# Moving small operations of the top-k selection and the norms from VectorE and GpSimd to ScalarE, in a fused cross-attention and feed-forward kernel

## The edit

- The negated maximum of a tile (`negm`, the bias of the exponential) is written by ACT, from a negated root `rs0n` that ACT writes once per batch entry, and no longer by DVE.
- The product of the inverted sum with the text mask (`w4`) is written by ACT in a step `winv`; DVE keeps the sum (`wsum`) and the reciprocal (`winv`).
- The masks are turned into numbers by ACT in two operations; DVE did it in eight. The host repeats the vision mask for the heads.
- `norm1` of all entries goes from DVE to ACT. `norm3` and `norm4` were on POOL for three entries each and on DVE for one; now ACT has `norm3/0` to `norm3/2`, `norm4/0` and `norm4/1`, DVE has `norm3/3` and `norm4/2`, POOL has `norm4/3`.
- `mixi/3` goes from DVE to POOL; `mixr` stays at three entries on DVE and one on POOL (entry 2 and no longer 3); `x1/1` goes from DVE to POOL and `x1/2` from POOL to DVE.
- A tile's selection is no longer one step `score` on DVE but steps `round0` to `round3`, `wsum` and `winv`, so that other steps, and rounds of two tiles, can stand between them.
- The lists of all four engines are in a new order.

```diff
...
 ORDER = {
...
     "act": """
-        s_kgen0 s_cols s_qlag s_plag rs0/0 s_trig rs0/1 s_m0 s_pexp score0/0 s_psin0 norm0/0 s_qsin s_psin1 score1/0
-        s_vw s_qexp score2/0 rs0/2 score3/0 score0/1 vw/0 attnT/0 s_cw1 score1/1 s_kern1 s_kern3 vw/1 s_t1
-        film_pre/0 score2/1 dft/0 s_freq s_wup score3/1 rs1/0 score0/2 s_cwup lift1/0 s_t2 score1/2 vw/2 ffn_up0/0
-        attnT/1 ffn_up1/0 score2/2 k1/0 norm0/1 rs2/0 s_wdn film_pre/1 vw/3 rs3/0 dft/1 rs0/3 score3/2 lift3/0
-        fold_up0/0 score0/3 fold_up1/0 k1/1 rs1/1 rs4/0 s_moe lift4/0 lift1/1 k1/2 attnT/2 q/0 score1/3 ffn_up0/1
...
+        s_kgen0 s_qlag s_plag s_masks s_cols rs0/0 s_m0 s_psin0 s_trig score0/0 s_qsin score1/0 s_pexp score2/0
+        s_moe winv0/0 s_t1 s_qexp winv1/0 score3/0 winv2/0 rs0/1 s_vw score0/1 s_psin1 norm0/0 winv3/0 score1/1
+        attnT/0 vw/0 rs0/2 score2/1 s_kern1 s_kern3 film_pre/0 dft/0 winv0/1 norm0/1 s_freq score3/1 score0/2 s_cw1
+        winv1/1 score1/2 rs0/3 s_wup winv2/1 winv3/1 rs1/0 norm1/0 s_t2 attnT/1 lift1/0 score2/2 vw/1 ffn_up0/0
+        ffn_up1/0 norm0/2 winv0/2 k1/0 rs2/0 film_pre/1 score3/2 dft/1 s_wdn rs3/0 winv1/2 norm3/0 s_cwup score0/3
+        lift3/0 winv2/2 fold_up0/0 fold_up1/0 score1/3 winv3/2 vw/2 rs1/1 norm1/1 attnT/2 lift1/1 ffn_up0/1
+        ffn_up1/1 rs4/0 score2/3 norm4/0 lift4/0 rs2/1 q/0 vw/3 winv0/3 k1/1 score3/3 dft/2 rs3/1 norm3/1 film_pre/2
...
     "dve": """
-        s_kgen0 s_consts s_wq stat0/0 s_qarg s_masks s_k0 stat0/1 s_parg0 nmr0/0 s_parg1 score0/0 s_coef s_edge
-        s_pc0 score1/0 s_pc1 s_pc2 s_pc3 score2/0 stat0/2 s_w1 score3/0 score0/1 weigh3/0 s_qc score1/1 s_kern1
-        film_in/0 s_kern3 score2/1 score3/1 mixr/0 score0/2 film_out/0 nmr0/1 film_add/0 s_bup stat1/0 weigh3/1
-        norm1/0 score1/2 score2/2 ffn_down/0 stat2/0 nmr0/2 norm2/0 film_in/1 stat0/3 stat3/0 score3/2 mixr/1
-        score0/3 film_out/1 weigh3/2 film_add/1 fold_down/0 stat1/1 stat4/0 s_v1 norm1/1 score1/3 scoreA0/0
-        scoreA1/0 scoreA2/0 film_in/2 s_misc scoreA3/0 ffn_down/1 stat2/1 norm2/1 maxT/0 x1/1 stat3/1 norm3/1 nmr0/3
...
+        s_kgen0 s_wq stat0/0 s_qarg s_consts s_k0 stat0/1 s_parg0 s_parg1 round0_0/0 round0_1/0 round1_0/0
+        round2_0/0 round1_1/0 stat0/2 round3_0/0 nmr0/0 round2_1/0 round0_2/0 round3_1/0 round0_3/0 wsum0/0
+        round1_2/0 s_coef winv0/0 stat0/3 wsum1/0 round2_2/0 round1_3/0 round3_2/0 winv1/0 round2_3/0 s_pc0
+        round0_0/1 round3_3/0 round0_1/1 round1_0/1 wsum2/0 round2_0/1 winv2/0 s_w1 round3_0/1 round1_1/1 wsum3/0
+        round0_2/1 s_qc s_pc1 winv3/0 round2_1/1 wsum0/1 s_pc2 winv0/1 round3_1/1 s_kern1 round1_2/1 s_pc3 film_in/0
+        s_kern3 round2_2/1 round0_3/1 nmr0/1 round3_2/1 round1_3/1 round0_0/2 wsum1/1 round2_3/1 wsum2/1 round3_3/1
+        round1_0/2 winv1/1 mixr/0 round0_1/2 winv2/1 round2_0/2 round3_0/2 s_bup wsum3/1 round1_1/2 film_out/0
+        winv3/1 film_add/0 nmr0/2 stat1/0 round2_1/2 round0_2/2 wsum0/2 s_edge round3_1/2 round1_2/2 winv0/2
...
     "pool": """
-        s_row s_ufly pick0/0 s_coef weigh0/0 pick1/0 s_qal weigh1/0 pick2/0 s_udense s_film pick3/0 weigh2/0
-        weigh3/0 pick0/1 s_dfly pick1/1 weigh0/1 pick2/1 film_pre/0 mixi/0 weigh1/1 s_dhigh pick3/1 weigh2/1 pick0/2
-        weigh3/1 s_dlow pick1/2 s_rows k1/0 weigh0/2 weigh1/2 x_bias/0 gain/0 x1/0 pick2/2 norm3/0 mixi/1 film_pre/1
-        weigh2/2 pick3/2 s_v1 weigh3/2 pick0/3 norm4/0 x_bias/1 pick1/3 weigh0/3 gain/1 mixi/2 film_pre/2 weigh1/3
-        k1/1 pick2/3 k1/2 x_bias/2 norm4/1 weigh2/3 pick3/3 weigh3/3 x_bias/3 gain/2 x1/2 film_pre/3 norm3/2 mixr/3
-        k1/3 norm4/2 gate0/0 gate1/0 gain/3 norm3/3 gate0/1 gate1/1 gate0/2 gate1/2 gate0/3 gate1/3
+        s_row s_ufly s_udense pick0/0 pick1/0 s_coef weigh0/0 weigh1/0 pick2/0 pick3/0 s_qal weigh2/0 s_film pick0/1
+        weigh3/0 s_dfly pick1/1 weigh0/1 film_pre/0 pick2/1 mixi/0 weigh1/1 pick3/1 s_dhigh weigh2/1 pick0/2
+        weigh3/1 s_rows pick1/2 s_dlow x_bias/0 weigh0/2 gain/0 x1/0 pick2/2 mixi/1 weigh1/2 film_pre/1 pick3/2
+        weigh2/2 weigh3/2 x_bias/1 s_v1 pick0/3 k1/0 pick1/3 gain/1 x1/1 mixi/2 mixr/2 film_pre/2 weigh0/3 k1/1
+        weigh1/3 pick2/3 k1/2 pick3/3 weigh2/3 weigh3/3 x_bias/2 gain/2 film_pre/3 mixi/3 x_bias/3 gate0/0 gate1/0
+        gain/3 norm4/3 gate0/1 k1/3 gate1/1 gate0/2 gate1/2 gate0/3 gate1/3
...
                     linked(a(rs0[:, b, 1, :], mv[:, 0, b, :, 1], ACT.Ln, bias=cst[:, 1:2], scale=1.0 + EPS))
                     settle()
                     a(rs0[:, b, :, :], rs0[:, b, :, :], ACT.Exp, scale=-0.5).then_inc(rs_done, 1)
+                    act.wait_ge(rs_done, ROOTED.index((step, b)) + 1)
+                    linked(a(rs0n[:, b, :], rs0[:, b, 0, :], ACT.Copy, scale=-1.0))
+                    settle()
                 elif step.startswith("rs"):
                     act.wait_ge(measured, MEASURED.index((f"stat{tile}", b)) + 1)
                     linked(a(rs[:, tile, b, :], mv[:, tile, b, :, 1], ACT.Ln, bias=cst[:, 0:1]))
...
                     last.then_inc(s["z_ready"], 1)
                     for t in range(NT):
                         last = a(XG[:, b, t, :], X[:, b, t, :], ACT.Identity, scale=rs0[:, b, 0, t:t + 1], bias=nmr[:, b, 0, t:t + 1])
+                    last.then_inc(norms["act"], 1)
+                elif step in ("norm1", "norm3", "norm4"):
+                    act.wait_ge(rs_done, ROOTED.index((f"rs{tile}", b)) + 1)
+                    src = XG if tile == 1 else X
+                    for t in range(NT):
+                        last = a(HN[:, b, t, :], src[:, b, t, :], ACT.Copy, scale=rs[:, tile, b, t:t + 1])
                     last.then_inc(norms["act"], 1)
                 elif step.startswith("lift"):
                     act.wait_ge(lift_ready, LIFTED.index((step, b)) + 1)
...
                     settle()
                     a(RSUM[:, :], RSUM[:, :], ACT.Exp, scale=-1.0).then_inc(s["sums_inverted"], 1)
                 elif step.startswith("score"):
-                    act.wait_ge(s["negmax_ready"], g + 1)
+                    act.wait_ge(s["first_round"], 2 * H0 * g + H0)
+                    linked(a(negm[:, g % 2, :], V8[:, g % 2, :, 0, 0], ACT.Copy, scale=rs0n[:, b, tile:tile + 1]))
                     if g >= 2:
                         act.wait_ge(s["selected"], g - 1)
+                    settle()
+                    act.wait_ge(s["first_round"], 2 * H0 * (g + 1))
                     for h in range(H0):
                         last = a(E0[:, g % 2, h, :], bank(step, b)[:, SK * h:SK * h + SK], ACT.Exp,
                                  bias=negm[:, g % 2, h:h + 1], scale=rs0[:, b, 0, tile:tile + 1])
                     last.then_inc(s["exps_done"], 1)
+                elif step.startswith("winv"):
+                    act.wait_ge(s["inverted"], g + 1)
+                    if g == 0:
+                        act.wait_ge(s["mask_ready"], 1)
+                    if g >= 2:
+                        act.wait_ge(s["attn_summed"], g - 1)
+                    a(w4[:, g % 2, :], sm[:, g % 2, 1, :], ACT.Copy, scale=tm4[:, g:g + 1]).then_inc(s["weights_ready"], 1)
                 elif step == "attnT":
                     act.wait_ge(s["attnT_ready"], b + 1)
                     if b >= 2:
...
                 elif step == "s_cols":
                     act.wait_ge(loaded["small"], 16)
                     a(tanhs[:, :], packs["small"][0][:, SMALL["gx0"][0]:SMALL["gf1"][1]], ACT.Tanh).then_inc(s["tanh_ready"], 1)
+                elif step == "s_masks":
+                    act.wait_ge(masks_loaded, 64)
+                    a(tm4[:, :], tmask8[:, :], ACT.Copy, scale=1.0 / H0)
+                    act.wait_ge(s["film_ready"], 1)
+                    a(maskrow[0:1, :, :].rearrange("p b k -> p (b k)"), vmask8[:, :], ACT.Copy, scale=-MASKED, bias=MASKED)\
+                        .then_inc(s["mask_ready"], 1)
                 elif step == "s_m0":
                     for i in range(B):
                         act.wait_ge(s["m0_ready"], i + 1)
...
 
             def settle(back=0):
                 dve.wait_ge(s["dve_link"], link[0] - back)
-
-            def weigh(i, g):
-
-                if i == 0:
-                    pass
-                elif i == 1:
-                    dve.wait_ge(s["selected"], g + 1)
-                    linked(nc.vector.tensor_reduce(sm[:, 0, :], sel[:, g % 2, :, :], AX.X, ALU.add))
-                elif i == 2:
-                    settle()
-                    linked(nc.vector.reciprocal(sm[:, 1, :], sm[:, 0, :]))
-                else:
-                    settle()
-                    ts(w4[:, g % 2, :], sm[:, 1, :], tm4[:, g:g + 1], None, ALU.mult).then_inc(s["weights_ready"], 1)
 
             for step, b in SCHEDULE["dve"]:
                 tile = int(step[-1]) if step[-1].isdigit() else 0
...
                     chain(tt(mxr[:, :, :, :], mx1[:, b % 2, :, :, :], hi, ALU.subtract))
                     chain(nc.vector.tensor_copy(mid, mxr[:, :, :, :]))
```

(113 more changed lines are left out.)

58 lines of the change are left out of this document (22 added, 36 removed).

## The computation

```python
def _L0_xattn_ref(x_text, x_vision, text_mask, vision_mask, ...):
    Q = (x_text @ Wq).reshape(Bb, Tt, H, DH)              # H = 4 heads, DH = 32
    K = (x_vision @ Wk).reshape(Bb, Gg, H, DH)            # Gg = 77
    scores = jnp.einsum('bthd,bghd->bhtg', Q, K) / np.sqrt(DH).astype(np.float32)
    scores = jnp.where(vision_mask[:, None, None, :], scores, -jnp.inf)
    topv, topi = jax.lax.top_k(scores, K_TOP)             # K_TOP = 32
    probs = jax.nn.softmax(topv, axis=-1)
    attn = jnp.zeros_like(scores).at[bi, hi, ti, topi].set(probs)
    attn_mean = attn.mean(axis=1)
    V = x_vision @ Wv
    c_t = jnp.einsum('btg,bgd->btd', attn_mean, V) * text_mask[..., None]
    x = layernorm(x_text, g_norm_in, b_norm_in)
    scale_in, shift_in = jnp.split(c_t @ W_film_in + b_film_in, 2, axis=-1)
    x = x * (1.0 + mod_gate * scale_in) + mod_gate * shift_in
    y = s4d(x, log_dt, A_re, A_im, C_re, C_im, D_skip)    # long convolution along the 512 tokens
    scale_out, shift_out = jnp.split(c_t @ W_film_out + b_film_out, 2, axis=-1)
    y = y * (1.0 + mod_gate * scale_out) + mod_gate * shift_out
    xt = x_text + y
    h = layernorm(xt, g_ffn, b_ffn)
    xt = xt + jax.nn.gelu(h @ W1 + b1, approximate=False) @ W2 + b2
    return layernorm(xt, g_norm_out, b_norm_out)

x = x + jnp.tanh(g_xattn[0]) * _L0_xattn_ref(_layernorm(x), ctx_768, mask_BxS_bf1, mask_BxS2_bf1, ...)
x = x + jnp.tanh(g_ffn[0])   * _L0_ffn_ref(_layernorm(x), ...)     # 512-wide butterfly MLP
x = x + jnp.tanh(g_xattn[1]) * _L1_xattn_ref(_layernorm(x), ctx_768, ...)   # 16 heads, full softmax
x = x + jnp.tanh(g_ffn[1])   * _L1_ffn_ref(_layernorm(x), ...)     # 8 experts, top 2
```

## Baseline

| what | value |
|---|---|
| time, median of 3 runs | 362.0 us (360.42 to 362.31) |
| profiled execution, its own time | 359.27 us |
| its span | 357.4 us |
| PE busy | 269.9 us (76%) |
| DVE busy | 283.1 us (79%) |
| ACT busy | 217.0 us (61%) |
| POOL busy | 195.2 us (55%) |
| chain of waits, by engine | PE 43%, DVE 30%, POOL 16%, ACT 2% |

### Its profile

How to read it: one execution, slowest core, us unless ns; L and a number is a source line. 1 busy time by engine, 2 the same in 40 slices (tenths; PEclk the granted TensorE clock), 3 DMA queues, 4 the chain that set the end, 5 groups by cost and what they waited for, 6 DMA issues and landing times.

```text
span 357.4 us, 6314 instructions
## 1 busy us (share of the span) xinstructions
PE 269.9 (76%) x1858; PEld 176.5 (49%) x1858; DVE 283.1 (79%) x1402; ACT 217.0 (61%) x472; POOL 195.2 (55%) x271
## 2 busy tenths in 40 slices
PE   1272000039999898859997899999899999999984
PEld 0241000017958677437577364776553662764463
DVE  4799998999999999998897998499671853287161
ACT  5999942108520495734573597646977775678551
POOL 3499999988699668994333627548404012020201
PEclk9987555558996999889999899999999998999999
DMA  7991000000000000000000000000000000000011
GB/s 245 383 373 49 1 1 0 1 0 4 3 1 3 0 2 2 1 0 0 3 0 3 0 1 2 0 3 0 2 1 3 0 3 0 2 29 2 0 32 60
DMA packets 6713, 10.82 MB, mean 30 GB/s; under 512 B 660, under 2 KB 4884, under 8 KB 6422
## 3 DMA queue, kind: packets, MB, share of 16 engines
q1 hardware_dynamic: 6678, 10.41, 8.3%
HBM read 9.36 MB, written 1.05 MB: 29 GB/s over the span
## 4 chain that ended last, share of the span: by engine, by line
PE 43%; DVE 30%; POOL 16%; issue 3%; DMA 3%; ACT 2%; SPq 1%; POOLq 0%; ACTq 0%; DVEq 0%
PE bank L446 40%; DVE R L1153 8%; DVE V L1144 5%; DMA X<-in_x 3%; DVE MT L1047 2%; POOL arena L1428 2%; POOL bt L1428 2%; POOL k0bd L1428 2%; POOL MT L1428 2%; DVE arena L1047 2%; PE bank L468 2%; POOL sel L1538 1%; DVE st L1093 1%; POOL sel L1428 1%; POOL HN L1485 1%
## 5 line engine op out<-in xcount | busy, mean ns | idle before, releaser
L782 ACT ACT_TABLE_LOAD x37 | 47.5, 1283 | 4.3 <-DMA pack_kgen<-in_kgen 3.7
L1153 DVE MATCH_REPLACE8 R<-V,R 128x77 f32<-128x77 f32 x192 | 40.4, 220 | 0.0
L509 PE MATMUL bank<-pack_first,ASUM 128*77 128x128 f32 x16 | 2.9, 314 | 48.7 <-POOL ASUM L1428 48.7
L788 ACT ACTIVATE arena<-bank 128x512 f32<-128x512 f32 (+2 forms) x67 | 34.8, 598 | 8.1 <-PE bank L446 5.3
L446 PE MATMUL bank<-arena,pack_dft 128*128 128x256 f32 x128 | 34.0, 426 | 5.9 <-DVE arena L1047 4.7
L446 PEld LDWEIGHTS bank<-arena,pack_dft 128*128 128x128 f32 x128 | 27.0, 215 | 13.4 <-DVE arena L1047 6.0
L1428 POOL TENSOR_TENSOR pack_bfly<-pack_bfly,bt 128x512 f32<-128x512 f32 x8 | 8.3, 1049 | 44.8 <-DVE pack_bfly L1047 30.2
L788 ACT ACTIVATE E<-bank,negm,rs 128x77 f32<-128x77 f32 x64 | 21.3, 416 | 18.3 <-DVE negm L1052 18.3
L788 ACT ACTIVATE rs<-mv,cst 128x4 f32<-128x4 f32 x28 | 7.9, 295 | 40.3 <-DVE mv L1096 40.2
L1144 DVE MAX8 V<-R 128x8 f32<-128x77 f32 x192 | 31.1, 222 | 0.0
L509 PEld LDWEIGHTS bank<-pack_first,ASUM 128*77 128x77 f32 x16 | 2.2, 170 | 49.8 <-POOL ASUM L1428 49.6
(11 more groups left out here) (226 smaller groups left out, 809.1 us busy)
## 6 DMA issues: line engine op xcount, KB each, us to landing
pack_bfly<-in_bfly SPq DMA_DIRECT2D x1, 2420.0 KB, 11.6
pack_dft<-in_dft SPq DMA_DIRECT2D x1, 1536.0 KB, 15.4
LO<-in_xT SPq DMA_DIRECT2D x4, 256.0 KB, 11.6
X<-in_x SPq DMA_DIRECT2D x4, 256.0 KB, 11.3
out_x<-X SPq DMA_DIRECT2D x4, 256.0 KB, 2.3
pack_ffn<-in_ffn SPq DMA_DIRECT2D x1, 512.0 KB, 15.9
pack_moe<-in_moe SPq DMA_DIRECT2D x1, 452.0 KB, 7.5
pack_film<-in_film SPq DMA_DIRECT2D x1, 432.0 KB, 6.2
```

Of the source, the lines that this page charges most:

```text
L509: last = nc.tensor.transpose(o[0:SK, P * t:P * t + P], ASUM[:, b % 2, t, :], I)
L782: nc.scalar.add_instruction(mybir.InstLoadActFuncSet(name=nc.get_next_instruction_name(), act_func_set_id=need, ins=[], outs=[]))
L788: return nc.scalar.activation(out, in_, func, **kw)
L1153: nc.vector.match_replace(R8[:, g % 2, r % 2, h, :], V8[:, g % 2, h, r, :], src, NEG)\
```

## On the chip

New time over old: 0.958, so faster.

| | before | after |
|---|---|---|
| time, median | 362.1 us (360.42 to 362.31, 4 runs) | 346.0 us (344.81 to 349.68, 4 runs) |
| ratio | | 0.958, 95% interval 0.951 to 0.966 |
| span of the profiled execution | 357.4 us | 344.0 us |
| PE busy and idle in it | 269.9 and 87.5 us | 273.5 and 70.5 us |
| DVE busy | 283.1 us | 261.5 us |

The change saves about 16 us. PE's idle time (the span less PE's busy time) falls by 17.0 us and its busy time rises by 3.6 us, which makes the 13.4 us between the two spans.

A forecast was written before the change was run, and what follows sets the result against it. DVE was taken to set the pace from 60 to 150 us, with POOL the next limit and PE dense later. 8 us from DVE and 1 us from faster norms, 9 us in all, gave 362 - 9 = 353 us, range 343 to 362.

The forecast's parts named there:

- the largest term: In the selection: two thirds of the 12 us taken off DVE where it sets the pace reach the end, 8 us.
- 15.7 us taken off DVE: Whole kernel: negated maxima 6.9 us, mask products 3.9 us and norm1 4.9 us leave DVE for ACT.
- 12 us were put where DVE was to set the pace: About three quarters of the 15.7 us lies in the stretch that DVE bounds; the rest comes later.
- the negated maxima and the mask products: In the selection: small operations moved from DVE to ACT, counted as 6.9 us and 3.9 us off DVE.
- POOL's 2.7 us of slack: From 60 to 90 us: POOL, the next limit, has little slack, so not all 12 us reach the end.
- PE's own pace: Later in the kernel: once PE is dense, its own work sets the rate, so not all 12 us reach the end.
- norm1, the other 4.9 us of DVE time: norm1 leaves DVE for ACT, 4.9 us; for the last entries it comes after the stretch that DVE bounds.
- 1 us for faster norms ahead of PE: Later in the kernel: norms moved off POOL to ACT run faster ahead of PE and save 1 us.
- The rival: PE or DVE waits on ACT's longer queue by more than DVE gives back: 366 us; chance of slower 0.11.

## Afterwards

### Why the prediction was right in its sign and range, and wrong in its reasons

The forecast was 353 us in a range of 343 to 362 us; the kernel takes 346.0 us against 362.1 us before, ratio 0.958 (0.951 to 0.966). The direction and the range held. The sum behind them did not, so that they held was luck: the largest term is worth nothing that can be measured, and the gain came from where the sum had 1 us.

**The main cause of the gain is that norm3 and norm4 run on ACT inside the new order of the lists.** With these norms alone put back on POOL and DVE the kernel takes 357.2 us, so 11 of the 16 us hang on them. The traces show the way. PE is all but full from 150 us on in the kernel after. With the norms back it waits 6.3 us for POOL's norms (1.5 us for ACT's in the kernel after) and 3.7 us for second-attention maxima that stand on DVE behind a norm. That norm takes DVE 3.42 us while POOL is running, and takes ACT 1.28 us. At this wait the granted clock falls from 1.00 to 0.50, and PE needs 5.9 us more for the same matmuls in the whole. Step by step against the kernel after, the one norm on DVE costs 7.4 us and POOL's norms some 6 us. Its place in DVE's list was the experiment's choice, so how much of the 11 us belongs to moving norms as such, and how much to that place, stays open.

**The step that was wrong: of 15.7 us taken off DVE, 12 us were put where DVE was to set the pace, and two thirds of them, 8 us, were to reach the end.** 10.8 of the 15.7 us were the negated maxima and the mask products, and they are worth nothing that shows: given back to DVE in the new kernel they cost nothing (347.1 us), and left out of the kernel before, with no work put elsewhere, they gain nothing (361.4 us, ratio 1.002, 0.998 to 1.006). Three things were misread. The durations were added up, but they overlap with other operations: without these 10.8 us DVE was busy for only 4.6 us less. A full DVE was taken for the bound from 60 to 150 us, but in the kernel before PE waits for the selection only until 77.6 us, and from 90 to 150 us it is idle for 5.6 us in all, so most of the 8 us had nothing to come back from. The rows of the kernel before show it (length, then busy us and instructions of PE, PEld, DVE, ACT, POOL, then PE's clock):

```profile
...
90.00:120.00 30.00, 28.70 (x157) 23.04 (x156) 29.14 (x170) 7.15 (x17) 25.07 (x31) 0.89 0.01 2
120.00:150.00 30.00, 25.74 (x150) 19.27 (x149) 29.32 (x203) 23.33 (x54) 22.61 (x31) 0.97 0.00 1
...
```

And at the start POOL was busy for 27 of 30 us as well: with DVE relieved, PE got the first entry 0.36 us earlier. The forecast named POOL's 2.7 us of slack and PE's own pace and still counted 8 us.

**norm1, the other 4.9 us of DVE time, is worth nothing either.** Back on DVE the kernel takes 345.5 us.

**The term that was far too small: 1 us for faster norms ahead of PE.** It was sized by the operations' durations. That was the wrong measure: with every norm3 and norm4 on ACT done twice, so that an entry takes the 2.4 us that POOL took, the kernel takes 347.2 us. What counted was the list in which a norm stood, behind or ahead of other work, and what ran beside it. On DVE it is no better than on POOL: with all of norm3 and norm4 there the kernel takes 368.1 us, and one tile took up to 1310 ns where the median is 280 ns.

**The order was left out of the sum.** Alone it is worth nothing: the new lists with all work on its old engines take 361.6 us (ratio 0.999, 0.996 to 1.001), though these lists had the same norm in the same dear place on DVE, which may hide a gain of some 6 us. The norms alone, on ACT in the old lists, take 360.9 us (0.996, 0.992 to 1.000). Together they give the 16 us. In the old lists, which left PE's entries less overlapped, a quicker norm was followed by the next wait; in the new ones PE has work ready behind each norm, so nothing but the norm holds it. That last sentence is a reading of the two traces, not shown by a run of its own. The 5 us beside the 11 us are not parted: with norm3 and norm4 on their old engines, the other moves make the difference between 361.6 and 357.2 us, but with the norms on ACT the small operations and norm1, each put back alone, make none. Set-up work of PE run in its idle start is a candidate for a small part: PE is busy for 9.8 us from 30 to 60 us where it did nothing, and with two of its steps put back late, and PE idle there again, the median is 349.2 us, but the intervals overlap, so this stays open.

**The rival was sound.** The prediction's other side was that PE or others come to wait for ACT's longer list, with 366 us. In the old lists that is what happens: with all moves to ACT made there the kernel takes 374.5 us, with the small ones alone 380.7 us, and with the mask product back on DVE 363.1 us. So the mask product on ACT cost 17.6 us there (POOL waited 28.1 us for it, and 14.8 us for DVE's), and in the new lists nothing. That places make this difference was not weighed.

What stays open is why the mask product on ACT is free in the new list: its places and the interleaved rounds changed together, and no run parted them.

### What to carry to other kernels

Time taken from a full engine can give back no more than the next engine waits for it: here PE was idle for 5.6 us from 90 to 150 us, and 8 us were counted. Where two engines are both busy for 27 or more of 30 us, time taken from one of them is not a gain until it is shown that the other doesn't set the pace; taking the work out and putting nothing in its place is a cheap test, and here it would have removed the largest term of the sum. A short operation that the matrix engine waits for belongs on an engine whose list is idle just then and which nothing slows, even if it is not the fastest for it. Moves and order are to be tried together: here each alone gave nothing clear, or cost 12 us, and both gave 16. A step that an experiment puts back has to stand somewhere in a list, and that place is part of what is measured: one norm ahead of the maxima cost 7.4 us.

### What the runs showed of the hardware that was not expected

- **An operation took DVE longer where POOL ran beside it.** With all of norm3 and norm4 on DVE, four tiles took it 0.85 to 0.87 us in each of the four entries in which POOL executed nothing at that time, and 2.32 to 3.13 us in the three in which POOL ran TENSOR_TENSOR operations of 256 or 512 columns (1.26 us in the one beside narrower ones); a single tile took 280 ns in the median and up to 1310 ns, and these operations of POOL take 1.2 to 1.3 us each at 512 columns. The negated maximum, 128x4, took DVE 211 to 981 ns in the kernel before, the longest beside a row of four such operations of POOL. On ACT the norm took 384 to 410 ns in all 36 cases, and the negated maximum 285 to 305 ns. The Trainium skill, page "SBUF — State Buffer", section "Who interferes with whom", says that a DVE operation of the `tensor_scalar` kind can take the port pair that DVE shares with GpSimd, and that whoever comes second is blocked for the whole instruction of the first. The longest of DVE's norm tiles, as long as one operation of POOL, agree with it.
- **ACT's norms took the same time wherever they stood.** Those with one operand per partition took 387 ns in the median, those with two 482 ns. The Trainium skill, page "ScalarE: Activation LUTs", section "What ACT_TABLE_LOAD costs", gives 186 ns plus 0.833 ns a column with immediate operands and about 93 ns for each per-partition one; for 128 columns that is an estimate of 386 and 479 ns, and the trace agrees.
- **A few waits of PE came back as slower matmuls.** Behind the wait of 3.65 us for DVE's maxima the granted clock was 0.50, the lower of its two levels (1.2 GHz), for 8 us. The same 1858 matmuls took 273.5 us after, 279.4 us with norm3 and norm4 on POOL and DVE, 288.3 us with them on DVE alone, and 287.7 us with the small operations in the old lists. In the last two more of the added span was in slower matmuls than in idle time: 14.8 of 22.4 us against the kernel after, and 16.7 of 22.9 us against the same lists with the mask product on DVE. Idle time alone does not say it: the kernel before, with another list of PE, was idle for 87.5 us and needed 269.9 us.
